# Spreading one block of a gate projection over two steps of an interleaved matmul order

**Trace summary.** One profiled execution on the slowest core, in us unless ns is written; L12 is line 12 of the kernel. 1 busy time (PEld: TensorE's weight loads), 2 busy tenths in 40 slices (PEclk: granted clock), 3 DMA queues, 4 the chain that ended last, 5 costly groups with the idle time before them and its releaser, 6 DMA issues.

```text
span 2138.5 us, 32353 instructions
## 1 busy us (share of the span) xinstructions
PE 2085.4 (98%) x10262; PEld 909.8 (43%) x10262; DVE 1763.1 (82%) x2808; ACT 1612.6 (75%) x3207; POOL 1124.8 (53%) x912
## 2 busy tenths in 40 slices
PE   8899999999999999999999999999999999999896
PEld 3344444444444444444444444444444444444332
DVE  8777887978878788887888879788787888876887
ACT  5777868787787877878778687877878778786576
POOL 0427366362754627556373663627546275563767
PEclk9999999999999999999999999999999999999999
DMA  6400001010000100001000010100001000010001
GB/s 217 148 11 13 28 21 40 1 50 11 30 31 1 50 11 30 30 21 41 1 31 30 20 40 1 51 11 29 31 1 50 11 30 30 21 40 1 21 1 40
DMA packets 15355, 68.19 MB, mean 32 GB/s; under 512 B 1952, under 2 KB 3616, under 8 KB 9936
## 3 DMA queue, kind: packets, MB, share of 16 engines
q1 hardware_dynamic: 15184, 66.10, 8.8%
HBM read 49.32 MB, written 16.78 MB: 31 GB/s over the span
## 4 chain that ended last, share of the span: by engine, by line
PE 78%; DVE 9%; issue 7%; ACT 2%; POOL 2%; DMA 1%; DVEq 0%; SPq 0%; ACTq 0%; POOLq 0%
PE work L1424 9%; PE work L1425 9%; PE work L1426 9%; PE work L1556 9%; PE work L1546 8%; PE work L1557 8%; PE work L1547 8%; PE acc L1424 4%; PE acc L1425 4%; PE acc L1426 4%; DVE ffn_tmp L1049 3%; PE acc L1480 1%; PE work L1575 1%; DVE zT L1069 1%; PE work L1493 1%
## 5 line engine op out<-in xcount | busy, mean ns | idle before, releaser
L1049 DVE SCALAR_TENSOR_TENSOR ffn_tmp<-work,par,ffn_tmp 128x512 f32<-128x512 f32 x768 | 573.5, 747 | 157.3 <-PE work L1547 126.4
L1330 POOL TENSOR_TENSOR zT<-zT,tmp 128x512 f32<-128x512 f32 x419 | 555.6, 1335 | 150.7 <-ACT tmp L625 147.3
L1321 POOL TENSOR_TENSOR f_ring<-ffn_tmp,f_ring 128x512 f16<-128x512 f32 x256 | 296.6, 1159 | 466.2 <-ACT f_ring L608 465.9
L1069 DVE SCALAR_TENSOR_TENSOR zT<-work,par,zT 128x512 f32<-128x512 f32 x541 | 401.5, 745 | 135.4 <-PE work L1557 134.6
L625 ACT ACTIVATE tmp<-work,par 128x512 f32<-128x512 f32 x419 | 286.0, 684 | 242.2 <-PE work L1557 239.0
L1556 PE MATMUL work<-f_ring,q 128*128 128x512 f16 x1024 | 390.2, 381 | 11.7 <-DVE zT L1069 2.3
L1557 PE MATMUL work<-f_ring,q 128*128 128x512 f16 x1024 | 388.6, 379 | 0.0
L1424 PE MATMUL work<-xT_ring,win 128*128 128x512 f16 x992 | 376.5, 380 | 2.9 <-issue 1.9
L1425 PE MATMUL work<-xT_ring,win 128*128 128x512 f16 x992 | 376.0, 379 | 0.0
L1426 PE MATMUL work<-xT_ring,win 128*128 128x512 f16 x992 | 376.0, 379 | 0.0
L1546 PE MATMUL work<-nT,q 128*128 128x512 f16 x960 | 365.3, 381 | 9.9 <-DVE ffn_tmp L1049 4.3
(11 more groups left out here) (138 smaller groups left out, 2715.4 us busy)
## 6 DMA issues: line engine op xcount, KB each, us to landing
xr<-x_dram SPq DMA_DIRECT2D x15, 1024.0 KB, 4.8
out_dram<-x1b SPq DMA_DIRECT2D x15, 1024.0 KB, 3.8
conv_acc<-xT_dram SPq DMA_DIRECT2D x28, 512.0 KB, 3.7
x1b<-q_dram SPq DMA_DIRECT2D x4, 1024.0 KB, 5.1
ffn_tmp<-q_dram SPq DMA_DIRECT2D x4, 1024.0 KB, 4.8
ffn_tmp<-win_dram SPq DMA_DIRECT2D x2, 1024.0 KB, 9.0
xr<-xT_dram SPq DMA_DIRECT2D x2, 512.0 KB, 5.1
x1b<-win_dram SPq DMA_DIRECT2D x2, 512.0 KB, 6.2
```

The source lines that it names most:

```text
L1049: nc.vector.scalar_tensor_tensor(fa[:, s % 2, :], bank(c, "fc1", (s, g))[:, :], col(COL_S1 + KD * s + g), fa[:, s % 2, :], ALU.mult, ALU.a ...
L1069: nc.vector.scalar_tensor_tensor(zT[:, m, :], src[:, :], scale, zT[:, m, :], ALU.mult, ALU.add).then_inc(s_zd, 1)
L1321: nc.gpsimd.tensor_tensor(f_ring[:, q, 1, :], fs[:, s % 2, :], f_ring[:, q, 0, :], ALU.subtract).then_inc(s_flo, 1)
L1330: nc.gpsimd.tensor_tensor(zT[:, m, :], zT[:, m, :], tmp[:, m - 2, :], ALU.add).then_inc(s_zp, 1)
```

**Old kernel.**

| What | Value |
|---|---|
| median of three runs | 2140.45 us (2139.52 to 2140.49) |
| the profiled execution: its own time, its span | 2140.25 us, 2138.5 us |
| TensorE (PE) busy | 2085.4 us, 98% |
| VectorE (DVE) busy | 1763.1 us, 82% |
| ScalarE (ACT) busy | 1612.6 us, 75% |
| GpSimd (POOL) busy | 1124.8 us, 53% |
| granted TensorE clock over the span | 0.995 |
| the chain that ended last | PE 78%, DVE 9%, issue 7%, ACT 2%, POOL 2%, DMA 1% |

**Computes.**

```python
x_and_z = x @ W_in + b_in                     # 512 -> 2 x 1024
x_proj, z = jnp.split(x_and_z, 2, axis=-1)
# causal convolution over 4 tokens of x_proj, then a tanh recurrence over the tokens -> x_s4
y = jax.nn.sigmoid(z) * x_s4
x = layernorm(x + (y @ W_out + b_out))        # 1024 -> 512
h = layernorm(x) * ln_gamma + ln_beta
f = silu(h @ dequant(fc1_q) + fc1_bias)       # 512 -> 2048, scales in groups of 128 inputs
x = layernorm(x + (x + 0.5 * (f @ dequant(fc2_q) + fc2_bias)))
```

**Patch.** Only the third block of the gate's projection (e = 2) moves. Before, its four groups stand ahead of the four places of step 3. After, groups 0 and 1 stand ahead of places 2 and 3 of step 2, group 2 ahead of place 0 of step 3, and group 3 ahead of place 2 of step 3. The loops of TensorE's body are rewritten around tables; every other product keeps its place, and `ORDER`, from which the banks and their waits are taken, has the same items in the same order.

```diff
+Z_BEFORE = {(2 * e - 1, i): ((e, i),) for e in range(3, KE) for i in range(KD)}
+Z_BEFORE.update({(2, 2): ((2, 0),), (2, 3): ((2, 1),), (3, 0): ((2, 2),), (3, 2): ((2, 3),)})
+Z_AFTER = {(0, 3): tuple((0, k) for k in range(KD)), (1, 1): ((1, 0),), (1, 2): ((1, 1),), (1, 3): ((1, 2), (1, 3))}
+CH_AT = {0: 0, **{2 * e - 1: e for e in range(1, KE)}}
...
+STEP_ORDER = [step_order(s) for s in range(STEPS)]
+ORDER = [item for items in STEP_ORDER for item in items if item[0] not in ("z", "out")]
...
-                for e in range(1, KE + 1):
-                    for i in range(4):
-                        if e == 1:
-                            products(R, 1, i)
-                            if R.has_m and i > 0:
-                                z_proj(R, 1, i - 1)
-                        if R.has_m and 1 < e < KE:
-                            z_proj(R, e, i)
...
-                        if e > 1:
-                            products(R, 2 * e - 1, i)
...
+                for s in range(STEPS):
+                    for i in range(KD):
+                        for e, k in Z_BEFORE.get((s, i), ()):
+                            z_proj(R, e, k)
+                        if out_at(s, i):
+                            out_step(R, *out_at(s, i))
+                        products(R, s, i)
+                        for e, k in Z_AFTER.get((s, i), ()):
+                            z_proj(R, e, k)
...
+                    if s in CH_AT:
+                        ch_step(R, CH_AT[s])
```

More of the change, by code:

```diff
@@ L132, in n_zadd, with out_at, step_order @@
     return sum(not on_dve(*q, c) for q in FC2[KD:KD * k + m + 1])
[L135 to L153, removed]
+Z_BEFORE = {(2 * e - 1, i): ((e, i),) for e in range(3, KE) for i in range(KD)}
+Z_BEFORE.update({(2, 2): ((2, 0),), (2, 3): ((2, 1),), (3, 0): ((2, 2),), (3, 2): ((2, 3),)})
+Z_AFTER = {(0, 3): tuple((0, k) for k in range(KD)), (1, 1): ((1, 0),), (1, 2): ((1, 1),), (1, 3): ((1, 2), (1, 3))}
+CH_AT = {0: 0, **{2 * e - 1: e for e in range(1, KE)}}
+def out_at(s, i):
+    at = 4 * (s // 2 - 2) + i if s % 2 == 0 else -1
+    if s > 2 * KE - 2:
+        at = 4 * (KE - 2) + 4 * (s - 2 * KE + 1) + i - 1
+    first, end = (0, 4 * (KE - 2)) if s <= 2 * KE - 2 else (4 * (KE - 2), 4 * KE)
+    return (at // 4, at % 4) if first <= at < end else None
+def step_order(s):
+    items = []
+    for i in range(KD):
+        items += [("z", q) for q in Z_BEFORE.get((s, i), ())]
+        items += [("out", out_at(s, i))] * (out_at(s, i) is not None)
+        items += [("fc1", (s, i))] * (s < KF) + [("fc2", (s - LAG, i))] * (s >= LAG)
+        items += [("z", q) for q in Z_AFTER.get((s, i), ())]
+        items += [("select", 0)] * (s == STEP_SEL and i == 1)
+    return items + [("ch", CH_AT.get(s))] * (s in CH_AT) + [("u", 0)] * (s == STEP_U)
+STEP_ORDER = [step_order(s) for s in range(STEPS)]
+ORDER = [item for items in STEP_ORDER for item in items if item[0] not in ("z", "out")]
 BANK = {item: n % 3 for n, item in enumerate(ORDER)}
@@ L1677, in body @@
                             norm_T(R.b, k)
-                for i in range(4):
[L1679 to L1683, removed]
-                for e in range(1, KE + 1):
-                    for i in range(4):
-                        if e == 1:
-                            products(R, 1, i)
-                            if R.has_m and i > 0:
-                                z_proj(R, 1, i - 1)
-                        if R.has_m and 1 < e < KE:
-                            z_proj(R, e, i)
-                        if R.has_m and e == KE and i > 0:
-                            out_step(R, KE - 2, i - 1)
-                        if e > 1:
-                            products(R, 2 * e - 1, i)
-                        if R.has_f and 2 * e - 1 == STEP_SEL and i == 1:
-                            u_select(R.f, bank(R.f, "select", 0), bank_before(R, "select", 0))
[L1699 to L1709, removed]
@@ new lines, in body @@
+                for s in range(STEPS):
+                    for i in range(KD):
+                        for e, k in Z_BEFORE.get((s, i), ()):
[5 more added lines that the diff above has]
+                            z_proj(R, e, k)
+                        if s == STEP_SEL and i == 1:
+                            u_select(R.f, bank(R.f, "select", 0), bank_before(R, "select", 0))
+                    if s in CH_AT:
+                        ch_step(R, CH_AT[s])
+                    if s == STEP_U:
@@ L1710, in body @@
                         u_proj(R.f, bank(R.f, "u", 0), bank_before(R, "u", 0))
[L1712 to L1715, removed]
             def first_rounds():
```

**Estimate beforehand.** TensorE was taken to bound the kernel, waiting for its banks' readers in steps 2 and 3. Losses of about 0.05 us (ScalarE) and 0.05 us (VectorE) made +0.1 us a round, +1.4 us in all: 2141.5 us, range 2133 to 2147 us.

**Effect.** Change in run time: +0.36%.

| What | Before | After |
|---|---|---|
| median of 6 runs | 2140.47 us (2138.46 to 2144.17) | 2149.10 us (2146.47 to 2150.01) |
| ratio, with its 95% interval | | 1.0036 (1.0024 to 1.0048) |
| one steady round, from the trace | 129.86 us | 130.43 us |

The kernel became 8.6 us slower (the ratio in the table is not the quotient of the two medians, which is 1.0040); the forecast's range ended at 2147 us. The round, taken from the start of the small `ch` product that closes step 1 to the same product one round later, is the sharper measure: in the steady rounds of either trace it repeats within about 0.1 us. It is 0.57 us longer, and 14 rounds of that are 8.0 us.

What follows compares the result with a forecast made beforehand.

Steps and rivals of the forecast that it cites:

- Where TensorE's waits lie: TensorE, steps 2 and 3: waits for bank readers waste about 0.95 us and 0.15 us, about 15 us over 14 rounds.
- ScalarE takes the lead back: Steps 2 and 3: later ScalarE reads delay step 3's second fc2 product 0.7 us, a net loss of about 0.05 us.
- VectorE adds 0.05 us: Two places without z after step 3's second fc2 product: VectorE, idle 0.76 us today, may add 0.05 us.
- Nothing else moves: Whole kernel: the change removes no work; the forecast has terms for the z groups, none for the output projection.
- The sum: Whole kernel: +0.1 us a round, +1.4 us in all, predicted time 2141.5 us.
- The rival, a shorter delay of ScalarE's: Step 3: copies shrink or move; half the 0.6 us lead kept gives 2136 us, all 2132; faster by over 0.2%: 0.27.

**Why the prediction was wrong.**

Times within a round are counted from the small product that closes step 1; fc1 and fc2 are the first and the second feed-forward product, and the z groups are the four moved groups of the gate's projection.

**The cause.** The change made a round 0.57 us longer. That has two parts, and with one of them alone the rounds took 130.25 and 130.03 us, against 129.86 before and 130.43 with both.

- The four z groups cost 0.39 us, lost in one operation of VectorE that stands still beside a later GpSimd. The z groups fill TensorE's waits in step 2, but push ScalarE's reads of that step's last two products 0.5 to 0.7 us later. ScalarE's read of step 3's first product follows in order, 0.66 us later, and TensorE waits for it before step 3's second fc2 product (0.80 us, where it waited 0.15 before). So step 3's third fc2 product, and GpSimd's adds behind it, come late, and GpSimd's next subtraction ends at 14.58 us in place of 14.19. VectorE's 4-element operation for the last norm stands still until that subtraction ends: 0.93 us in place of 0.56. VectorE is late by 0.39 us from there on, and TensorE, which was on time at step 4's second fc1 product (13.40 us, 13.39 before), waits for it and starts the third at 15.31 us in place of 14.92.
- The last two groups of the output projection, moved by the same rewrite, cost 0.17 us: four fc2 products follow each other with nothing between, and the last waits for its bank, 0.15 us.

Two experiments show the first chain. In one GpSimd computed the last norm's reciprocal standard deviation (rstd) ahead of its subtraction, so that no GpSimd operation ran beside VectorE's 4-element operation: it took 0.17 us, and with the same z groups the third fc1 product of step 4 was back at 14.92 us. (The round as a whole gained less, as told below.) In the other the root was taken away. With ScalarE's 0.52 us copy moved behind step 3's silu, step 3's second fc2 product started at 7.51 us in place of 8.04, the subtraction ended at 14.06 us, and the same z groups cost 0.04 us a round (129.74 against 129.70 us). The end of GpSimd's subtraction and the round move together:

| Kernel | subtraction ends, us from the end of step 1 | round, us |
|---|---|---|
| before | 14.19 | 129.86 |
| z groups moved | 14.57 | 130.25 |
| before, copy moved | 14.03 | 129.70 |
| z groups moved, copy moved | 14.06 | 129.74 |

**Where TensorE's waits lie: right.** The prediction read about 0.95 us of waiting in step 2 and put two z groups there. They filled about two thirds of it: 22 matmuls took 5.08 us after, where 16 took 4.41, and by the 0.217 us of an unhindered matmul about 0.3 us of waiting is left.

**ScalarE takes the lead back: right, to 0.03 us.** The prediction put step 3's second fc2 product 0.7 us later; it came 0.67 us later, with one z group (0.65 us) more done. Up to there the change costs 0.02 us, where 0.05 was forecast.

**VectorE adds 0.05 us: this term failed.** The prediction allowed 0.05 us for VectorE in the places behind that product that have no z group, and so 0.1 us a round in all. The z groups cost 0.39 us a round: at most 0.02 us up to step 4's second fc1 product, and 0.37 us behind it, through VectorE. The prediction followed TensorE and ScalarE product by product, looked at VectorE only for idle time ahead of its reads, and did not follow GpSimd at all. VectorE reached step 4 on time (its 4-element operation started at 13.67 us against 13.65) and lost 0.37 us inside one operation that waits for no semaphore of GpSimd's. The profile of before already had that wait: 0.56 us for an operation that takes 0.17 us with no GpSimd operation beside it, ending 0.02 us behind GpSimd's subtraction.

The trace agrees for this `tensor_scalar`: 0.93, 0.56 and 0.17 us for the same 4 elements, by how much of a GpSimd subtraction that had started first was left. The mode itself stands in no trace.

**Nothing else moves: this reading failed.** The prediction took the diff as a move of the z groups only and put nothing on the output projection. Its last two groups, one place earlier, were 0.17 us a round, 2.4 us in 14 rounds.

**The sum.** The forecast was +0.1 us a round, 1.4 us in all. 0.39 and 0.17 us are 0.56 us a round, and 14 rounds are 7.8 us; 8.6 us were measured. The last 0.8 us are within what the runs of one kernel differ by (5.7 us for before, 3.5 us for after) and were not looked into. Whole kernels are the blunter measure: the z groups alone were 4.1 us slower and the output groups alone 1.2 us, 5.3 in all, with intervals of 3.0 to 7.1 and 0 to 4.1 us, in which the 5.5 and 2.4 us of the rounds lie. The direction, slower, was forecast, but a loss of over 0.2% had a chance of only 0.23; it came.

**The rival, a shorter delay of ScalarE's: it does not hold as the change stands.** The prediction named it for the case that ScalarE's copies ahead of its read shrink or move, so that TensorE keeps part of its 0.6 us lead. As the change stands the lead was all given back. With the copy out of its way the kernel got faster, to 2139.07 us, but the kernel of before got as fast by the same move alone (2138.26 us), so that gain is the copy's, not that of the z groups. The z groups did then keep a lead of 0.33 us up to step 4's second fc1 product (12.88 us against 13.21), and the third, which waits for VectorE, started at 14.79 us against 14.76: a lead kept in step 3 was worth nothing here, while VectorE and GpSimd set step 4.

**My own account of the two traces, corrected by the runs.** From the traces I first counted 0.17 us for TensorE's later end of step 3 and 0.21 us for step 4 as two costs. They are one. TensorE was at most 0.02 us late at step 4's second fc1 product and 0.39 at its third, so the 0.17 us had been absorbed in between and is no share of the loss. With GpSimd's rstd ahead of its subtraction the VectorE operation took 0.17 us whether or not the z groups were moved, step 3 still ended 0.18 us late with them, and the two kernels took the same round, 130.10 and 130.08 us. That swap is no repair: it made the kernel of before 0.22 us a round slower, since GpSimd's queue then ran late and a convolution step of VectorE took 1.34 us in place of 0.73. These 0.61 us, less the 0.39 saved on the 4-element operation, are the 0.22.

**What to carry to other kernels.**

When a bound engine waits in one step, work moved there delays whatever the other engines do behind that step's products; follow the move through every in-order queue, GpSimd's too, until each is back on time. Look in the profile for small operations whose duration exceeds what their few elements take elsewhere: where they end with an operation of another engine they are probably waits in disguise, and a later queue on that engine lengthens them. When a change rewrites an order as a table, compare the old and the new order item by item; here two groups that nobody spoke of were a third of the loss.

**What the runs showed of the hardware.**

- A VectorE `tensor_scalar` on 128x4 fp32 took 0.17 us alone and 0.56 to 0.93 us beside a running GpSimd subtraction with both inputs in SBUF, and ended 0.02 to 0.03 us behind it in each round. Another VectorE operation on 128x4, a `scalar_tensor_tensor` with both inputs in SBUF, took 1.23 us in each round both before and after and ended 0.02 us behind a GpSimd add; the same operation for the other norms took 0.16 us. The change left it as it was.
- A VectorE `scalar_tensor_tensor` on 128x512 with its inputs in SBUF (a convolution step) took 0.73 us at this place of the round before, and 1.34 us where GpSimd's queue ran later: it began under a GpSimd subtraction that had 0.79 us to go, and ended 0.55 us behind it. That the subtraction held it up is inferred from these times. The VectorE operations around it that read PSUM stayed at 0.74 us.
